# Cross layers' output product in three products of rounded high and low parts, and norms that transpose a scaled row block

### Which function is being tuned?

```python
# B, L, S = 4, 128, 128; D = 256; 16 heads of 128 in the cross layers; float32 throughout
x = L0(x, ctx)      # attention over 256 positions, 16 heads of 64, output product, norm
x = L1(x, ctx)      # grouped attention with a mask, output product, norm
def L2(x, xf_1, xf_2, ...):
    x = x + cross_attention(layer_norm(x, ln1...), xf_1, wq1, ..., wo1, bo1, bias_k1, bias_v1)
    x = x + cross_attention(layer_norm(x, ln2...), xf_2, wq2, ..., wo2, bo2, bias_k2, bias_v2)
    h = layer_norm(x, ln_mlp...)
    return x + gelu(h @ w_fc1 + b_fc1) @ w_fc2 + b_fc2
def cross_attention(q_in, kv_in, ...):
    qh = (q_in @ wq + bq).reshape(b, q_len, 16, 128)
    kh = concatenate([(kv_in @ wk + bk).reshape(b, t, 16, 128), bias_k])   # one learnt key
    vh = concatenate([(kv_in @ wv + bv).reshape(b, t, 16, 128), bias_v])   # one learnt value
    weights = softmax(einsum('bqhk,bthk->bhqt', qh, kh) / sqrt(128))
    ctx = einsum('bhqt,bthk->bqhk', weights, vh).reshape(b, q_len, 16 * 128)
    return ctx @ wo + bo                                                   # the output product
x = L2(x, ctx, ctx)
x = L3(x, ctx)      # masked self attention, masked cross attention, MLP, a norm ahead of each
def _layer_norm(x, scale, offset):
    mu, var = mean(x), var(x)
    return (x - mu) * rsqrt(var + 1e-5) * scale + offset
```

### What does the change do?

The output product of pairs 0 to 5 of each cross layer is taken as high x high + low x high + high x low (context part x weight part), all of type fp32r, where high is the value rounded and low is the rest, rounded. VectorE writes the context's high part with the addition of the learnt value, and its low part with two more operations that read the bank again. VectorE copies 512 weight columns per pair to their high part between the maximum and the reciprocal of the next step; GpSimd subtracts to get the low part. Pairs 6 and 7 stay as they were. In the norms, two VectorE operations scale the centred rows in place, 128 columns each, and TensorE transposes each half. The weight parts lie in layer 0's query and key parts and in one new tile; layer 3's queries and denominators move into the work tile.

```diff
--- before.py
+++ after.py
@@ -121,7 +121,6 @@
         self.PT = sb("small_probsT", 4, 512)
         self.cu = sb("small_contextT", 512)
         self.small_ctx = sb("small_context", D)
-        self.diag = self.small_ctx[:, 0:P]
         self.cxT = sb("small_context_normalisedT", KC, P)
         self.l1_k = sb("l1_keysT", KC, P)
         self.l1_km = sb("l1_masked_keysT", KC, 512)
@@ -135,12 +134,16 @@
         self.l2_E = self.work[:, 0:3 * 2 * (P + 1)].rearrange("p (n h t) -> p n h t", n=3, h=2)
         self.l2_PT = sb("l2_probsT", 2, D)
         self.l2_cx = sb("l2_contextT", 2, D)
+        self.l2_cx_parts = sb("l2_contextT_parts", 2, 2, D, dtype=F32R)
+        third = sb("output_weights_parts", 2, 512, dtype=F32R)
+        self.l2_wo_parts = [t[:, :, :, :].rearrange("p a b n -> p a (b n)") for t in (self.l0_q_parts, self.l0_k_parts)]
+        self.l2_wo_parts.append(third[:, :, :])
         self.gT = self.work[:, 7168:8192].rearrange("p (f t) -> p f t", f=8)
         self.l3_k = [sb(f"l3_masked_keysT{i}", KC, 2, P) for i in range(2)]
-        self.l3_q = sb("l3_queriesT", KC, P)
+        self.l3_q = self.work[:, 0:KC * P].rearrange("p (c t) -> p c t", c=KC)
         self.l3_v = [sb(f"l3_values{i}", 16 * 32 + 16) for i in range(2)]
         self.l3_ones = sb("l3_ones_between_zeros", 48)
-        self.l3_den = sb("l3_denominators_inverse", 2, P)
+        self.l3_den = self.work[:, 256:512].rearrange("p (m t) -> p m t", m=2)
 
         self.bank = {n: ctx.enter_context(nc.psum_tensor(n, [P, 512], F32)) for n in (
             "scores0", "scores1", "probsT0", "probsT1", "context", "output", "project", "filler")}
@@ -622,7 +625,7 @@
         super().__init__(g, 1e-5)
         self.scale, self.offset, self.bias = g.col(scale), g.col(offset), bias
         self.centred, self.h, self.t_full, *self.half, self.xb = g.counts(
-            "norm", centred_ready=1, diagonal_ready=1, transposed_in_bank=KC, hT_first_half_ready=1,
+            "norm", centred_ready=1, normalised_ready=KC, transposed_in_bank=KC, hT_first_half_ready=1,
             hT_second_half_ready=1, x_plus_bias_ready=1)
 
     def dve_normalise(self, e):
@@ -631,16 +634,17 @@
         e.tensor_scalar(g.hn[:, :], self.source, self.mv[:, 0:1], None, ALU.subtract).then_inc(self.centred.sem, 1)
         e.wait_ge(*self.centred.at(1))
         e.wait_ge(*self.rstd.at(1))
-        e.tensor_scalar(g.diag, g.ident, self.rs, None, ALU.mult).then_inc(self.h.sem, 1)
+        for c in range(KC):
+            hn = g.hn[:, c * P:c * P + P]
+            e.tensor_scalar(hn, hn, self.rs, None, ALU.mult).then_inc(self.h.sem, 1)
 
     def pe(self, e, warm, after=0):
         g = self.g
         g.keep_warm(e, "scores1", warm)
-        e.wait_ge(*self.h.at(1))
         for c in range(KC):
+            e.wait_ge(*self.h.at(c + 1))
             bank = g.claim(e, f"probsT{c}", self.half[c].at(1))
-            e.matmul(bank[:, 0:P], g.hn[:, c * P:c * P + P], g.diag, start=True, stop=True)\
-                .then_inc(self.t_full.sem, 1)
+            e.transpose(bank[:, 0:P], g.hn[:, c * P:c * P + P], g.ident).then_inc(self.t_full.sem, 1)
         g.keep_warm(e, "scores1", after)
 
     def act(self, e):
@@ -1072,6 +1076,7 @@
 
     SCALE = 128 ** -0.5
     STEPS = NPAIR + 3
+    ROUNDED = NPAIR - 2
 
     def __init__(self, g, layer, kv, norm, used):
         self.g, self.layer, self.kv, self.norm, self.used = g, layer, kv, norm, used
@@ -1081,6 +1086,9 @@
             "l2", queries_in_bank=NPAIR, queries_ready=2 * NPAIR, scores_in_bank=NPAIR, negmax_ready=NPAIR,
             exp_ready=NPAIR, recip_ready=NPAIR, probs_normalised=NPAIR - 1, last_probs_normalised=1,
             probsT_in_bank=NPAIR, probsT_ready=NPAIR, context_in_bank=NPAIR, context_ready=NPAIR, output_added=NPAIR)
+        self.cx_high, self.wo_high, self.wo_low = g.counts(
+            "l2", context_high_ready=self.ROUNDED, output_weights_high_ready=self.ROUNDED,
+            output_weights_low_ready=self.ROUNDED)
         st = g.stats(3 * 3 * 2).rearrange("p (k n h) -> p k n h", k=3, n=3)
         self.nm, self.sums, self.rc = st[:, 0], st[:, 1], st[:, 2]
         for i in range(4):
@@ -1152,9 +1160,17 @@
             g.wait_weights(e, name)
         w = g.weights(name).rearrange("p (h n) -> p h n", h=4)
         e.wait_ge(*self.cx.at(n + 1))
-        for h in range(2):
-            mm = e.matmul(g.bank["output"][:, 0:D], self.pair(g.l2_cx[:, n % 2, :])[:, h, :], w[:, 2 * at + h, :],
-                          start=False, stop=n == NPAIR - 1 and h == 1)
+        if n < self.ROUNDED:
+            e.wait_ge(*self.wo_low.at(n + 1))
+            parts = g.l2_wo_parts[n % 3]
+            for h in range(2):
+                for a, b in ((0, 0), (1, 0), (0, 1)):
+                    mm = e.matmul(g.bank["output"][:, 0:D], self.pair(g.l2_cx_parts[:, n % 2, a, :])[:, h, :],
+                                  parts[:, b, h * D:h * D + D], start=False, stop=False)
+        else:
+            for h in range(2):
+                mm = e.matmul(g.bank["output"][:, 0:D], self.pair(g.l2_cx[:, n % 2, :])[:, h, :], w[:, 2 * at + h, :],
+                              start=False, stop=n == NPAIR - 1 and h == 1)
         mm.then_inc(self.acc_done.sem, 1)
 
     def pe_first(self, e):
@@ -1227,19 +1243,60 @@
             e.tensor_reduce(self.nm[:, n % 3, :], g.bank[f"scores{n % 2}"][:, 0:2 * (P + 1)]
                             .rearrange("p (h t) -> p h t", h=2), AX.X, ALU.max, negate=True)\
                 .then_inc(self.nmax.sem, 1)
+            if 0 <= n - 1 < self.ROUNDED:
+                self.weights_high(e, n - 1)
             e.wait_ge(*self.exp.at(n + 1))
             e.reciprocal(self.rc[:, n % 3, :], self.sums[:, n % 3, :]).then_inc(self.rec.sem, 1)
         if n == NPAIR - 1:
             self.normalise(e, n, self.last)
-        if 0 <= n - 2 < NPAIR:
+        if 0 <= n - 2 < self.ROUNDED:
             e.wait_ge(*self.c_full.at(n - 1))
             if n >= 4:
                 e.wait_ge(*self.acc_done.at(n - 3))
             learnt = g.col(f"l2_learnt_v{self.layer}")[:, 2 * (n - 2):2 * (n - 2) + 2]
+            e.tensor_tensor(self.pair(g.l2_cx_parts[:, n % 2, 0, :]),
+                            self.pair(g.bank[self.context_bank(n - 2)][:, 0:D]),
+                            learnt.unsqueeze(2).broadcast_to([P, 2, P]), ALU.add).then_inc(self.cx_high.sem, 1)
+            self.context_low(e, n - 2)
+        elif self.ROUNDED <= n - 2 < NPAIR:
+            e.wait_ge(*self.c_full.at(n - 1))
+            learnt = g.col(f"l2_learnt_v{self.layer}")[:, 2 * (n - 2):2 * (n - 2) + 2]
             e.tensor_tensor(self.pair(g.l2_cx[:, n % 2, :]), self.pair(g.bank[self.context_bank(n - 2)][:, 0:D]),
                             learnt.unsqueeze(2).broadcast_to([P, 2, P]), ALU.add).then_inc(self.cx.sem, 1)
 
 
+
+    def context_low(self, e, n):
+        g = self.g
+        e.wait_ge(*self.cx_high.at(n + 1))
+        learnt = g.col(f"l2_learnt_v{self.layer}")
+        bank = g.bank[self.context_bank(n)]
+        for h in range(2):
+            at = slice(h * P, h * P + P)
+            low = e.scalar_tensor_tensor(out=g.l2_cx_parts[:, n % 2, 1, at], in0=bank[:, at],
+                                         scalar=learnt[:, 2 * n + h:2 * n + h + 1],
+                                         in1=g.l2_cx_parts[:, n % 2, 0, at], op0=ALU.add, op1=ALU.subtract)
+        low.then_inc(self.cx.sem, 1)
+
+    def output_weights(self, n):
+        i, at = divmod(n, 2)
+        return self.g.weights(f"l2_o{self.layer}{i}")[:, 512 * at:512 * at + 512]
+
+    def weights_high(self, e, n):
+        g = self.g
+        if n % 2 == 0:
+            g.wait_weights(e, f"l2_o{self.layer}{n // 2}")
+        if n >= 3:
+            e.wait_ge(*self.acc_done.at(n - 2))
+        elif self.layer == 0 and n == 0:
+            e.wait_ge(self.kv.l0.s_full, NPAIR)
+        e.tensor_copy(g.l2_wo_parts[n % 3][:, 0, :], self.output_weights(n)).then_inc(self.wo_high.sem, 1)
+
+    def weights_low(self, e, n):
+        g = self.g
+        e.wait_ge(*self.wo_high.at(n + 1))
+        e.tensor_tensor(g.l2_wo_parts[n % 3][:, 1, :], self.output_weights(n), g.l2_wo_parts[n % 3][:, 0, :],
+                        ALU.subtract).then_inc(self.wo_low.sem, 1)
 
     def pool_first(self, e):
         g = self.g
@@ -1249,6 +1306,8 @@
     def pool_step(self, e, n):
         if n < NPAIR - 1:
             self.normalise(e, n, self.probs)
+        if 0 <= n - 1 < self.ROUNDED:
+            self.weights_low(e, n - 1)
 
     def normalise(self, e, n, done):
         g = self.g
```

### What did one profiled run look like?

The page is one execution under the profiler, slowest core; times in us unless marked ns, Lnnn a source line. Parts: engine busy times, 40 slices in busy tenths (PEclk is TensorE's granted clock), DMA queues, the critical chain, the costliest instruction groups (busy, mean ns, idle before and its releaser), DMA issues.

```text
span 210.3 us, 4123 instructions; the slowest of 8 cores (207.6 to 210.3 us)
## 1 busy us (share of the span) xinstructions
PE 199.6 (95%) x1478; PEld 159.7 (76%) x1478; DVE 110.6 (53%) x353; ACT 104.3 (50%) x340; POOL 45.4 (22%) x70
## 2 busy tenths in 40 slices
PE   7899999999999998999999999999999989899895
PEld 7877877778676666577899887998889866666693
DVE  0139788674754569525433344333451469589510
ACT  2143663456631349742585514865628069039350
POOL 3001301426410832652032201221110110110100
PEclk9999999999999999999999999999999999999999
DMA  6999999999998899947800003999930000000000
GB/s 138 254 325 318 300 332 302 277 284 270 334 335 290 244 312 327 317 157 238 245 0 0 0 3 104 279 285 329 365 142 0 0 5 0 0 3 0 3 0 25
DMA packets 10243, 37.55 MB, mean 179 GB/s; under 512 B 1392, under 2 KB 1904, under 8 KB 9584
## 3 DMA queue, kind: packets, MB, share of 16 engines
q1 hardware_dynamic: 9936, 35.20, 54.2%
q0 software_dynamic: 288, 2.10, 2.6%
HBM read 37.16 MB, written 0.13 MB: 177 GB/s over the span
## 4 chain that ended last, share of the span: by engine, by line
PE 64%; DMA 10%; DVE 8%; issue 8%; ACT 5%; POOL 3%; POOLq 0%; DVEq 0%
DMA work<-in_l_rows 8%; PE output L1156 6%; PE project L344 5%; PE project L1112 4%; PE filler L1112 3%; PE filler L354 3%; PE output L1300 3%; PE filler L988 3%; ACT work L478 3%; PE scores L367 3%; DMA rows_and_weight_ring<-in_first 3%; PE project L1013 3%; PE scores L1124 3%; PE context L395 2%; PE context L1143 2%
## 5 line engine op out<-in xcount | busy, mean ns | idle before, releaser
L478 ACT ACTIVATE work<-scores,stats 128x256 f32<-128x256 f32 x32 | 14.9, 477 | 16.2 <-DVE stats L525 16.2
L1156 PE MATMUL output<-rows_and_weight_ring,l_contextT 128*128 128x256 f32 x64 | 16.6, 385 | 0.5 <-DVE l_contextT L1239 0.3
L555 POOL TENSOR_TENSOR work<-work,stats 128x512 f32<-128x512 f32 x8 | 8.3, 1040 | 39.1 <-DVE stats L542 39.1
L1209 ACT ACTIVATE work<-scores,stats 128x129 f32<-128x129 f32 x32 | 11.5, 365 | 10.4 <-DVE stats L1227 10.4
L988 PEld LDWEIGHTS filler<-ctxT,rows_and_weight_ring 128*128 128x128 f32 x124 | 15.0, 192 | 1.9 <-issue 1.7
L1257 POOL TENSOR_TENSOR work<-work,stats 128x256 f32<-128x256 f32 x14 | 8.6, 611 | 33.3 <-DVE stats L1231 33.3
L988 PE MATMUL filler<-ctxT,rows_and_weight_ring 128*128 128x128 f32 x124 | 15.7, 277 | 0.0
L344 PEld LDWEIGHTS project<-rows_and_weight_ring 128*128 128x128 f32 x104 | 13.3, 202 | 3.1 <-issue 1.9
L344 PE MATMUL project<-rows_and_weight_ring 128*128 128x128 f32 x104 | 13.8, 288 | 0.8 <-DMA rows_and_weight_ring<-in_first 0.8
L615 POOL TENSOR_TENSOR stats<-stats,minus_half 128x1 f32<-128x1 f32 x7 | 3.8, 541 | 45.4 <-DVE stats L610 45.4
L1512 ACT ACTIVATE masked_scores<-masked_scores,stats 128x128 f32<-128x128 f32 x32 | 10.5, 391 | 5.1 <-DVE stats L1569 4.7
(11 more groups left out here) (267 smaller groups left out, 488.3 us busy)
## 6 DMA issues: line engine op xcount, KB each, us to landing
rows_and_weight_ring<-in_l_v SPq DMA_DIRECT2D x12, 512.0 KB, 19.3
rows_and_weight_ring<-in_l_qk SPq DMA_DIRECT2D x8, 512.0 KB, 12.9
rows_and_weight_ring<-in_l_k SPq DMA_DIRECT2D x8, 512.0 KB, 23.6
rows_and_weight_ring<-in_l_q SPq DMA_DIRECT2D x8, 512.0 KB, 8.9
rows_and_weight_ring<-in_l_o SPq DMA_DIRECT2D x8, 512.0 KB, 6.5
rows_and_weight_ring<-in_l_m SPq DMA_DIRECT2D x8, 512.0 KB, 12.1
l_value_rows<-in_l_rows SPq DMA_DIRECT2D x2, 1024.0 KB, 22.1
work<-in_l_rows POOLq DMA_DIRECT2D x2, 1024.0 KB, 14.2
```

The costliest lines, as they stand in the source:

```text
L478: a = e.activation(self.E[:, n % 3, h, i, :], self.S(h)[:, i, :], ACT.Exp, bias=self.nm[:, n % 3, h, i:i + 1], accum_out=self.sums[:, n % ...
L555: e.tensor_tensor(probs, probs, self.rc[:, n % 3, h, :].unsqueeze(2).broadcast_to([P, 2, D]), ALU.mult)\
L1156: mm = e.matmul(g.bank["output"][:, 0:D], self.pair(g.l2_cx[:, n % 2, :])[:, h, :], w[:, 2 * at + h, :], start=False, stop=n == NPAIR - 1 ...
L1209: a = e.activation(g.l2_E[:, n % 3, h, :], g.bank[f"scores{n % 2}"][:, h * (P + 1):(h + 1) * (P + 1)], ACT.Exp, bias=self.nm[:, n % 3, h:h ...
```

### How fast was the old version?

| | before |
|---|---|
| median of 2 runs | 212.11 us (211.91 to 212.31) |
| the profiled execution's own time | 212.33 us |
| its span, slowest core | 210.3 us (cores: 207.6 to 210.3) |
| TensorE matmul busy | 199.6 us, 95% |
| VectorE busy | 110.6 us, 53% |
| ScalarE busy | 104.3 us, 50% |
| GpSimd busy | 45.4 us, 22% |
| chain that ended last | PE 64%, DMA 10%, DVE 8%, issue 8%, ACT 5%, POOL 3% |
| granted TensorE clock | 1.000 on average |

### Did it help?

Run time stayed within half a per cent, up by 0.36%.

The changed kernel takes 212.29 us (median of 43 runs), the kernel before 211.47 us beside it (42 runs): ratio 1.0036, 95% interval 1.0023 to 1.0049. It is slower by 0.8 us, where 0.3 us faster was forecast. The time lies inside the range of 210.2 to 213.6 us, the direction is the other one.

What follows compares the result with a forecast made beforehand. The prediction took TensorE to bound the middle of each cross layer. From 212.1 us it added 0.3 for the cross layers and subtracted 0.6 for the norms, giving 211.8 us, range 210.2 to 213.6 us.

Steps and rivals of the forecast that it cites:

- TensorE bounds the middle steps, and the full step becomes 0.22 us shorter: Cross layers: TensorE sets the 2.87 us step; output product falls from 0.87 to 0.65 us, 0.66 us per layer over three steps.
- The price of one product: Rounded output product in cross layers: each of six instructions costs about 0.11 us, one of today's divided by two passes.
- The subtractions give 0.5 us back, once, in front of the last maximum: Cross layer's end: VectorE's two added subtractions delay the last score maximum 0.5 us, against TensorE arriving 0.5 to 0.7 us earlier.
- The sum for the two layers: Both cross layers together: net change of 0 to +0.6 us, taken as +0.3 us.
- GpSimd's weight subtraction slows VectorE by 0.2 us per layer: Cross layers: GpSimd's subtraction, about 1.04 us for 512 elements, fits but can slow VectorE, perhaps 0.2 us per layer.
- The weight copy hides behind the exponential: Cross layers: VectorE's weight copy of some 0.7 us fits in the 0.88 us it idles during the exponential.
- The norms give 0.1 us each, 0.6 us in all: Six norms: one instruction replaces two per product, 0.1 us on each half, 0.6 us in all; first half starts unchanged.
- The way to a slower end: Cross layers: VectorE's loop grows from about 2.5 to 3 us, replacing TensorE's period, ending at 214 us; over 2% slower: 0.04.

### Why was the prediction wrong?

**The main cause.** The kernel is 0.8 us slower because VectorE's two subtractions for the context's low part, 0.61 us together, stand in the path to the end of each cross layer at three places behind its full steps, and not at one, and hold TensorE up by 0.1 us in each of the three full steps too. With the rounded output product alone the kernel took 213.64 us against 211.35 before (ratio 1.0109); with the changed norms, all six products and only the subtractions left out, it took 208.87 us (ratio 0.988), and each cross layer 21.25 us instead of 23.1. With only pairs 0 to 2 in rounded parts it took 210.0 us, and each cross layer 21.9 us.

The sum for one cross layer, by the traces of three kernels (a context product is counted from the start of its first instruction):

| stretch | before | after | after, subtractions left out |
|---|---|---|---|
| first maximum to the context product of pair 3, with the full steps | 12.68 us | 12.49 us | 12.20 us |
| to the context product of pair 4, first step without queries | 2.31 us | 2.80 us | 2.14 us |
| to the maximum of the last pair | 1.10 us | 1.63 us | 1.10 us |
| to the next norm's statistics | 5.96 us | 6.16 us | 5.81 us |
| together | 22.05 us | 23.08 us | 21.25 us |

With the six products and the weight parts, but no subtractions, the layer is 0.8 us shorter than before (21.25 for 22.05). The subtractions cost 1.8 us: 0.29 in the first row, then 0.66, 0.53 and 0.35.

These are the places. While queries remain, TensorE has 0.45 us of scores and 0.89 us of queries between a context product and the output product that needs its result, and the subtractions hide there up to the last 0.1 us. In the changed kernel they end at 110.62 us and the first weight load of the output product starts at 110.67, 1.43 us behind the scores' first load; with the subtractions left out it is 1.34 us, and before it was 1.33. In the first step without queries TensorE stands still until pair 3's low part is there. Pair 4's low part delays the maximum of the last pair, which comes behind it on VectorE. Pair 5's low part delays its output product, in front of which the last context product cannot go. Pair 4's delay by VectorE's timeline, from the reciprocal of pair 6, first in the kernel before:

```profile
118.73 0.17 DVE L1231 RECIPROCAL stats<-stats 128x2 f32<-128x2 f32 x1 [0.88 <-ACT work L1209]
```

and in the changed kernel:

```profile
117.46 0.17 DVE L1249 RECIPROCAL stats<-stats 128x2 f32<-128x2 f32 x1 [0.54 <-ACT work L1225]
...
118.45 0.61 DVE L1276 SCALAR_TENSOR_TENSOR l_contextT_parts<-context,rows_and_weight_ring,l_contextT_parts 128x128 fp32r<-128x128 f32 x2
118.97 0.42 DVE L1243 TENSOR_REDUCE stats<-scores 128x2 f32<-128x258 f32 x1
```

From this reciprocal to the last maximum it is 1.01 us before (118.73 to 119.74) and 1.51 after (117.46 to 118.97).

**Step by step.**

- *TensorE bounds the middle steps, and the full step becomes 0.22 us shorter.* It became 0.07 us shorter (2.87 to 2.81, rounded). The price of one product, taken as half of an instruction of the kernel before, 0.11 us, was near: the products start 0.118 us apart, and with the subtractions left out the six take 0.71 us and the step is 0.16 us shorter. The rest, 0.09 us per step, is TensorE's wait for the subtractions, for which the forecast had no term in the full steps. The 0.077 us per product of layer 0, where each product has half the rows, fits this: by the trace of the kernel before, the twelve start in six pairs, the two of a pair 0.01 us apart and the pairs, behind the first, about 0.12 us apart. So a pair with half the rows each keeps the pace of one product with all rows. The Trainium skill, "TensorE: Matmul & The Clock Gate", section "The mechanism" in the part on packing small matmuls, says that the tiles of the array can each hold other weights and compute another output, and that tiles in different row groups overlap; the trace agrees, with these 0.01 us, though no run changed the row groups alone.
- *The subtractions give 0.5 us back, once, in front of the last maximum.* This is the step that failed. The 0.5 us at that place was right (0.53 measured); the same delay ahead of the output products of pairs 3 and 5 was not in the sum, and makes these two stretches 0.5 and 0.2 us longer per layer. And TensorE, which was to come 0.5 to 0.7 us earlier to the last maximum and pay for it, did not: it had gained 0.2 us and lost 0.5 on the way. The sum for the two layers was off as well: its own terms (0.5 to 0.7 us won, 0.5 and 0.2 lost, in each of two layers) give 0 to 0.4 us, not 0 to 0.6; 2.1 us were measured.
- *GpSimd's weight subtraction slows VectorE by 0.2 us per layer.* Wrong: without it a cross layer took 23.09 us, with it 23.08.
- *The weight copy hides behind the exponential.* Held: it took 0.42 to 0.74 us inside 0.88 us.
- *The norms give 0.1 us each, 0.6 us in all.* The mechanism was right, the size was half: a norm saves an instruction on each of its two halves, and the sum counted one. The stretches of the traces with a norm in them became shorter by 0.15 to 0.23 us each, 1.1 us over six norms, and with the norms alone the kernel took 210.45 us against 211.35 (ratio 0.9945, 0.9921 to 0.9969). A transpose not only takes one instruction for two: the following engine starts 0.16 us earlier and TensorE is free 0.19 us earlier. In one stretch, from layer 3's first norm to its second, 0.42 us went away (16.93 to 16.51 us). With the norms alone all 0.42 went, with the output product alone 0.26. So either change removes the 0.26 us, and only the other 0.16 is counted to the norm here. What removed the 0.26 us was not settled; the timeline of before shows VectorE 0.18 us without cause between two operations at 171.08 us, and those of the kernels with either change do not.
- *The way to a slower end, a longer period from VectorE and GpSimd in each other's way.* It did not come: the full step took 2.81 us, less than before, and the same cross layers took 23.09 us without GpSimd's subtraction.

The parts add up: 2.1 us lost in the cross layers, 1.1 us won in the norms and 0.26 us in that stretch leave 0.7 us, where 0.8 was measured. That the time fell inside the stated range is partly luck: the cross layers came out 1.8 us worse than forecast, the norms and that stretch 0.7 us better.

### What carries over to other kernels?

In a software pipeline the full steps and the last steps have different limits. Work added to an engine with idle time is free only while enough other work of the bounding engine lies between the result and its use. So lay the two lengths side by side for the full step (here 0.1 us was missing), and again for every one of the last steps, the drain, in which that other work is gone. Here rounded parts pay, by 0.2 us per layer, for the pairs whose turn comes while queries remain: with pairs 0 to 2 rounded a cross layer took 21.9 us where before it took 22.05, and with the norms changed too the kernel took 0.9929 of the time before. Four of a pair's six products need only the context's high part, yet all six wait for the low part; to send those four first was not tried.

### What did the runs show of the hardware that had not been expected?

VectorE's copy of 512 weight columns took 0.42 us, where a copy of 512 elements out of a bank takes 0.68 us. The Trainium skill, "VectorE: DVE Perf Modes", section "Mode 2×_2P", says that a float32 copy from on-chip memory can use both read ports and so do two elements a cycle, and one out of a bank cannot; the traces agree. Where such a copy and a GpSimd operation overlapped for long, the one that began later became longer; a copy of 0.42 us that began less than 0.1 us ahead of GpSimd's end (110.87 and 110.93) did not. Timeline of the changed kernel, first GpSimd's subtraction that began with the copy, then a copy that began inside one:

```profile
105.53 0.42 DVE L1293 CAST l_keys_parts<-rows_and_weight_ring 128x512 fp32r<-128x512 f32 x1
105.54 1.36 POOL L1298 TENSOR_TENSOR l_queries_parts<-rows_and_weight_ring,l_queries_parts 128x512 fp32r<-128x512 f32 x1
...
107.43 1.09 POOL L1298 TENSOR_TENSOR l_keys_parts<-rows_and_weight_ring,l_keys_parts 128x512 fp32r<-128x512 f32 x1
...
108.07 0.74 DVE L1293 CAST output_weights_parts<-rows_and_weight_ring 128x512 fp32r<-128x512 f32 x1
```

GpSimd's first subtraction took 1.36 us, its later ones 1.09. The second copy ends 0.29 us behind GpSimd's subtraction (108.81 and 108.52). Without GpSimd's weight subtraction the same copy took 0.42 us. With the context's subtractions left out it took 1.26 us (109.10 to 110.36), from just behind the start of a GpSimd subtraction of 1.09 us (108.98 to 110.07), and again ended 0.29 us behind it. The context's own subtractions, which read a bank, stayed at 0.61 us per pair with and without GpSimd beside them.
